# Second stage's transposes and router products strewn into its main product, rescaled x1 as the output's base, and expert results added into the output

**Profile.** The page is one execution under the profiler, slowest core; times in us unless marked ns, Lnnn a source line. Parts: engine busy times, 40 slices in busy tenths (PEclk is TensorE's granted clock), DMA queues, the critical chain, the costliest instruction groups (busy, mean ns, idle before and its releaser), DMA issues. The chain is left out here.

```text
span 1926.1 us, 26655 instructions
## 1 busy us (share of the span) xinstructions
PE 1783.5 (93%) x8000; PEld 1457.0 (76%) x8001; DVE 801.0 (42%) x1210; ACT 598.6 (31%) x692; POOL 788.0 (41%) x890
## 2 busy tenths in 40 slices
PE   6999999999999999999999999994999758887993
PEld 5888888888888788878888888883777647666883
DVE  8853420000102454444553545444666465244441
ACT  2311111111112343334443344433433124243330
POOL 0007777767775565654332333330000003444221
PEclk9999999999999999999999999996888759998997
DMA  5223333322223666665665676667353248797655
GB/s 205 102 99 90 90 90 95 95 82 77 93 93 121 211 216 199 212 198 191 215 225 194 232 249 222 210 224 268 131 191 115 96 163 251 177 262 208 170 130 150
DMA packets 126911, 319.79 MB, mean 166 GB/s; under 512 B 23005, under 2 KB 23380, under 8 KB 126732
## 3 DMA queue, kind: packets, MB, share of 16 engines
q1 hardware_dynamic: 78444, 183.45, 27.2%
q0 software_dynamic: 46928, 132.47, 24.8%
q10 hardware_dynamic: 1440, 2.62, 0.4%
HBM read 226.92 MB, written 96.49 MB: 168 GB/s over the span
## 5 line engine op out<-in xcount | busy, mean ns | idle before, releaser
L751 PE MATMUL ps_y<-w_hi,xT_lo 128*128 128x512 f32 x1600 | 628.8, 393 | 8.1 <-DVE w_lo L557 2.5
L753 PE MATMUL ps_y<-w_hi,xT_hi 128*128 128x512 f32 x1600 | 625.0, 391 | 0.0
L752 PE MATMUL ps_y<-w_lo,xT_hi 128*128 128x512 f32 x1600 | 624.1, 390 | 0.0
L697 DVE SCALAR_TENSOR_TENSOR msg<-msg,winv,part_hi 128x1024 f32 x176 | 225.6, 1282 | 355.1 <-ACT part_hi L514 355.1
L496 ACT ACTIVATE y_out<-ps_y 128x512 f32<-128x512 f32 x200 | 119.9, 599 | 780.7 <-PE ps_y L753 771.8
L751 PEld LDWEIGHTS ps_y<-w_hi,xT_lo 128*128 128x128 f32 x1600 | 301.0, 188 | 78.1 <-issue 11.1
L753 PEld LDWEIGHTS ps_y<-w_hi,xT_hi 128*128 128x128 f32 x1600 | 300.9, 188 | 63.8
L752 PEld LDWEIGHTS ps_y<-w_lo,xT_hi 128*128 128x128 f32 x1600 | 301.1, 188 | 62.2
L419 POOL DMA_INDIRECT msg<-y_scratch,row_idx x176 | 185.2, 1052 | 338.5 <-PE ps_u L796 300.3
L557 DVE TENSOR_TENSOR w_lo<-w_stage,w_hi 128x1024 fp32r<-128x1024 f32 x80 | 94.4, 1217 | 325.8 <-ACT w_hi L490 325.8
L352 POOL DMA_INDIRECT slot_scratch<-rec_buf,scat_idx x160 | 203.9, 1275 | 62.9 <-issue 44.8
(11 more groups left out here) (243 smaller groups left out, 2070.2 us busy)
## 6 DMA issues: line engine op xcount, KB each, us to landing
y_scratch<-y_out SPq DMA_DIRECT2D x190, 256.0 KB, 2.1
w_stage<-w_all SPq DMA_DIRECT2D x80, 512.0 KB, 5.1
e_stage<-w SPq DMA_DIRECT2D x64, 512.0 KB, 5.3
u_scratch<-u_sb SPq DMA_DIRECT2D x20, 512.0 KB, 3.0
sum_scratch<-x SPq DMA_DIRECT2D x11, 512.0 KB, 3.0
u_sb<-u_scratch SPq DMA_DIRECT2D x10, 512.0 KB, 4.1
u_rows<-u_scratch SPq DMA_DIRECT2D x10, 512.0 KB, 5.0
y_root<-y_scratch SPq DMA_DIRECT2D x10, 512.0 KB, 5.8
```

What stands on the lines that cost most here:

```text
L697: nc.vector.scalar_tensor_tensor(m, m.bitcast(F32), winv[:, ds(g, 1)], part_hi[:, j, :].bitcast(F32), ALU.mult, ALU.subtract)
L751: nc.tensor.matmul(ps_y[:, (half * T + t) % 4, :], lo, w_hi[half][:, k, :], start=(k == 0), stop=False)
L752: nc.tensor.matmul(ps_y[:, (half * T + t) % 4, :], hi, w_lo[half][:, k, :], start=False, stop=False)
L753: i = nc.tensor.matmul(ps_y[:, (half * T + t) % 4, :], hi, w_hi[half][:, k, :], start=False, stop=(k == KT - 1))
```

**Timings so far.**

| what | value |
|---|---|
| median of 3 runs | 1923.17 us |
| profiled execution | 1927.62 us, span 1926.1 us |
| PE busy | 1783.5 us (93%) |
| DVE / ACT / POOL busy | 801.0 / 598.6 / 788.0 us |
| granted TensorE clock, mean | 0.952 |
| DMA | 319.79 MB, mean 166 GB/s |
| chain that ended last: DMA sum_scratch<-y_sb,row_col / DMA sum_scratch<-null | 4% / 3% of the span |

**Reference program.**

```python
# first and second stage
u = xn @ root + bias + sum_r mean_r(xn) @ weight[r]        # xn = layernorm(x)
z = concat([u, xn]) @ w_gate + b_gate
x1 = x + tanh(u) * z + xn * (1 - z)
# third stage
xn2 = layernorm(x1)
probs = softmax(xn2 @ router_w + router_b)                  # 9 columns: 8 experts and the null one
gates = probs kept at the two largest, 0 elsewhere
y[e] = gelu(xn2 @ w1[e]) @ w2[e]
out = x1 + sum_e gates[e] * y[e] + gates[null] * xn2
```

**Patch.** In the second stage the transposes and the router's matmuls are issued one by one behind the three matmuls of each k of `gate`: transposes of u(t + 1) and router matmuls of tile t - 3 in the first half of the columns, transposes of xn2(t - 2) in the second. The gate's result is copied half by half, and one extra store of x1 is dropped. In the third stage the null expert's part is computed from x1 alone: with g the null gate, s the inverse deviation and m the mean, x1 + g * xn2 = (1 + g s) x1 - g s m. ScalarE makes this for the ten tiles before the first chunk and stores them in `out` (`keep_base`); GpSimd's chunk results are added into `out`; the scaling and adding of xn2 and the last copy are gone. Unused lanes of a chunk are given the numbers of distinct tokens that the expert doesn't have, with a gate of zero, where they all had one spare row before; VectorE and TensorE make these numbers.

```diff
-    sum_dram = dram("sum_scratch", [NP + P, D], F32)
+    x1_dram = dram("x1_scratch", [NP, D], F32)
...
-                    sp.dma_start(x1_t[T, :, :], x1[:, (T - 1) % 2, :]).then_inc(g_x1s[T % 2], 16)
-                    sp.wait_ge(g_x1s[0], 16 * (T // 2 + 1))
+                    sp.wait_ge(g_x1s[0], 16 * (T // 2))
...
                     def high_u(t):
                         act.wait_ge(g_ut, t + 1)
                         if t >= 2:
-                            act.wait_ge(g_z, t - 1)
+                            act.wait_ge(g_z, 2 * (t - 1))
                         nc.scalar.activation(uT_hi[:, t % 2, :], ps_tu[:, :, :].rearrange("p a n -> p (a n)"), ACT.Copy).then_inc(g_uhi, 1)
 
-                    def copy_z(t):
-                        act.wait_ge(g_z, t + 1)
+                    def copy_z(t, h):
+                        act.wait_ge(g_z, 2 * t + h + 1)
                         if t >= 1:
                             act.wait_ge(g_dve, 2 * t - 1)
-                        nc.scalar.activation(z_sb[:, :], ps_z[:, :, :].rearrange("p a n -> p (a n)"), ACT.Copy).then_inc(g_zc, 1)
+                        nc.scalar.activation(z_sb[:, h * H:(h + 1) * H], ps_z[:, h, :], ACT.Copy).then_inc(g_zc, 1)
 
                     def copy_n2(t):
                         act.wait_ge(g_n2t, t + 1)
                     high_u(0)
                     act.wait_ge(g_par[0], 48)
                     nc.scalar.activation(rows_hi[:, :], rows[:, :], ACT.Copy).then_inc(g_rhi, 1)
-                    wg_high(0)
-                    high_u(1)
-                    for k in range(1, KT):
+                    for k in range(KT):
                         wg_high(k)
                     act.wait_ge(g_cst, 3)
                     tanh(0)
                     norm(0)
                     for t in range(T):
+                        if t >= 1:
+                            copy_z(t - 1, 1)
+                            tanh(t)
+                            norm(t)
                         if t + 1 < T:
-                            tanh(t + 1)
-                            norm(t + 1)
-                        copy_z(t)
-                        if t >= 1:
-                            copy_n2(t - 1)
-                        if t + 2 < T:
-                            high_u(t + 2)
+                            high_u(t + 1)
+                        copy_z(t, 0)
+                        if t >= 2:
+                            copy_n2(t - 2)
+                    copy_z(T - 1, 1)
+                    copy_n2(T - 2)
                     copy_n2(T - 1)
 
...
-                        dve.wait_ge(g_zc, t + 1)
+                        dve.wait_ge(g_zc, 2 * t + 2)
...
                             i = nc.vector.bn_stats(bst2[:, h, :], x1[:, b, h * H:(h + 1) * H])
+                        if t + 2 < T:
+                            low_u(t + 2)
...
-                    wg_low(0)
-                    low_u(1)
-                    for i in range(1, KT):
+                    for i in range(KT):
                         wg_low(i)
                     make_u(2)
                     difference(0)
+                    low_u(1)
                     for t in range(T):
                         add_z(t)
-                        if t + 2 < T:
-                            low_u(t + 2)
                         update(t)
                         if t + 3 < T:
                             make_u(t + 3)
...
-                    def turn_u(t):
-                        pe.wait_ge(g_u, t + 1)
-                        if t >= 1:
-                            pe.wait_ge(g_ulo, t)
-                        for k in range(KT):
-                            m = nc.tensor.transpose(ps_tu[:, k // 4, (k % 4) * P:(k % 4 + 1) * P], u_sb[:, t % 4, k * P:(k + 1) * P], ident[:, :])
-                        m.then_inc(g_ut, 1)
+                    def turn_u(t, k):
+                        if k == 0:
+                            pe.wait_ge(g_u, t + 1)
+                            if t >= 1:
+                                pe.wait_ge(g_ulo, t)
+                        m = nc.tensor.transpose(ps_tu[:, k // 4, (k % 4) * P:(k % 4 + 1) * P], u_sb[:, t % 4, k * P:(k + 1) * P], ident[:, :])
+                        if k == KT - 1:
+                            m.then_inc(g_ut, 1)
+
+                    def turn_n2(t, k):
+                        if k == 0:
+                            pe.wait_ge(g_xn2, t + 1)
+                            if t >= 1:
+                                pe.wait_ge(g_n2c, t)
+                        m = nc.tensor.transpose(ps_tn[:, k // 4, (k % 4) * P:(k % 4 + 1) * P], xn2[:, t % 2, k * P:(k + 1) * P], ident[:, :])
+                        if k == KT - 1:
+                            m.then_inc(g_n2t, 1)
+
+                    def router(t, k):
+                        o = ps_log[:, 0, t * NX1:(t + 1) * NX1]
+                        if k == 0:
+                            pe.wait_ge(g_n2c, t + 1)
+                            nc.tensor.matmul(o, pick[:, 2, :], rows[:, 0:NX1], start=True, stop=False)
+                        m = nc.tensor.matmul(o, xn2T[:, k * P:(k + 1) * P], rw[:, k, :], start=False, stop=(k == KT - 1))
+                        if k == KT - 1:
+                            m.then_inc(g_log, 1)
 
                     def gate(t):
                         pe.wait_ge(g_ulo, t + 1)
-                        if t >= 1:
-                            pe.wait_ge(g_zc, t)
                         for h in range(2):
                             w = slice(h * H, (h + 1) * H)
+                            if t >= 1:
+                                pe.wait_ge(g_zc, 2 * t - 1 + h)
                             nc.tensor.matmul(ps_z[:, h, :], pick_z[:, :], rows_z[:, w], start=True, stop=False)
                             for k in range(KT):
                                 if t == 0 and h == 0:
...
                                 nc.tensor.matmul(ps_z[:, h, :], uT_lo[:, t % 2, c], wg_hi[:, k, w], start=False, stop=False)
                                 nc.tensor.matmul(ps_z[:, h, :], uT_hi[:, t % 2, c], wg_lo[:, k, w], start=False, stop=False)
                                 m = nc.tensor.matmul(ps_z[:, h, :], uT_hi[:, t % 2, c], wg_hi[:, k, w], start=False, stop=(k == KT - 1))
-                        m.then_inc(g_z, 1)
-
-                    def turn_n2(t):
-                        pe.wait_ge(g_xn2, t + 1)
-                        if t >= 1:
-                            pe.wait_ge(g_n2c, t)
+                                if k == KT - 1:
+                                    m.then_inc(g_z, 1)
+                                if h == 0 and t + 1 < T:
+                                    turn_u(t + 1, k)
+                                if h == 0 and t >= 3:
+                                    router(t - 3, k)
+                                if h == 1 and t >= 2:
+                                    turn_n2(t - 2, k)
+
+                    def each(stage, t):
                         for k in range(KT):
-                            m = nc.tensor.transpose(ps_tn[:, k // 4, (k % 4) * P:(k % 4 + 1) * P], xn2[:, t % 2, k * P:(k + 1) * P], ident[:, :])
-                        m.then_inc(g_n2t, 1)
-
-                    def router(t):
-                        pe.wait_ge(g_n2c, t + 1)
-                        o = ps_log[:, 0, t * NX1:(t + 1) * NX1]
-                        nc.tensor.matmul(o, pick[:, 2, :], rows[:, 0:NX1], start=True, stop=False)
-                        for k in range(KT):
-                            m = nc.tensor.matmul(o, xn2T[:, k * P:(k + 1) * P], rw[:, k, :], start=False, stop=(k == KT - 1))
-                        m.then_inc(g_log, 1)
-
-                    turn_u(0)
-                    turn_u(1)
+                            stage(t, k)
+
+                    each(turn_u, 0)
                     pe.wait_ge(g_cst, 6)
                     pe.wait_ge(g_rlo, 1)
                     pe.wait_ge(g_par[1], 16)
                     for t in range(T):
                         gate(t)
-                        if t >= 1:
-                            turn_n2(t - 1)
-                        if t + 2 < T:
-                            turn_u(t + 2)
-                        if t >= 1:
-                            router(t - 1)
-                    turn_n2(T - 1)
-                    router(T - 1)
+                    each(router, T - 3)
+                    for t in (T - 2, T - 1):
+                        each(turn_n2, t)
+                        each(router, t)
...
-            null_gate = sb(ph, "null_gate", [P, 2], F32)
-            null = sb(ph, "null", [P, 2, D], F32)
+            null = sb(ph, "null", [P, 2, T], F32)
+            base_late = sb(ph, "base_late", [P, 2, D], F32)
             e_stage = sb(ph, "e_stage", [P, 4, D], F32)
             w1_hi = [sb(ph, f"w1_hi{i}", [P, KT, F], F32R) for i in range(2)]
             w1_lo = [sb(ph, f"w1_lo{i}", [P, KT, F], F32R) for i in range(2)]
-            w2_hi = [sb(ph, f"w2_hi{i}", [P, FK, D], F32R) for i in range(2)]
```

(157 more changed lines are left out.)

**After the run.** Faster: a run takes 3.7% less time than it did.

| | before | after |
|---|---|---|
| median, runs | 1924.60 us (1922.12 to 1928.16), 4 | 1854.62 us (1852.45 to 1857.74), 4 |
| ratio, 95% interval | | 0.963 (0.9611 to 0.9649) |
| span of the profiled execution | 1926.1 us | 1850.7 us |
| granted TensorE clock, mean | 0.952 | 0.972 |
| DMA | 319.79 MB | 314.13 MB |

The kernel is 3.7% faster. The 75.4 us between the two spans fall into four stretches, cut at instructions that both kernels have. "Router read" is VectorE's first reduction of the logits, "hidden block" the transposes of a chunk's hidden values, of which there are 22.

The account below looks back on a forecast made before the run. TensorE, at a reduced clock, was taken to pace the second stage and GpSimd's chain of adds the third stage's first chunks. Sum: 1923 - 13 - 37 - 17 + 6 = 1862 us, range 1845 to 1884.

Parts of the forecast that it names:

- The chunks: Third stage: GpSimd's chain of adds paces the first chunks; ten to eleven chunks at 12.3 instead of about 15.9 us, gaining 37 us.
- The forecast's rival: Third stage: DMA queues set the slow chunks, only the copy's 17 us come back, 1949 us; chance of slower 0.02.
- The second stage: Second stage: TensorE's clock rises from 0.88 to near 1, some weight loads are hidden better; gain 13 us.
- half a microsecond: Second stage: loss expected from the later copy of the gate's result, half a microsecond.
- The last copy: End of the third stage: the copy to the output goes after the last chunk's add lands near 1908; gain 17 us.
- The base: Start of the third stage: ten ScalarE passes, mostly hidden, and 10.5 MB of loads and stores beside first weights; cost 6 us.

**Why the prediction was right, and where its terms were off.**

The kernel went from 1924.60 to 1854.62 us, and 1862 us had been forecast, within 1845 to 1884. The main cause of the gain is that the null expert's part left the third stage's chunks: taken out of the kernel before, with nothing else changed, it let the 21 steps of the chunks fall from 301.4 to 258.0 us and the kernel from 1921.33 to 1881.42 us. The changed kernel computes that part from x1 ahead of the chunks and its 21 steps take 258.9 us. The second cause is the second stage: changed alone, it brought the kernel from 1923.27 to 1904.89 us.

- **The chunks, forecast 37 us, measured 42.5.** The claim was that GpSimd's chain of adds paces the first chunks and TensorE would pace them without it, at 12.3 us. The second half holds: TensorE is busy 50.0 of 50 us there after the change. The first half is too narrow. With the null adds taken out of that chain and their bytes and GpSimd's instructions kept, only 12.1 us of the 43.4 went, and the kernel's median fell by 7.0 us. With the bytes cut from 128 rows to one, another 17.9 us went, and the last 13.4 us went with all that was left: GpSimd's scaling (3.0 us a tile), copies and issues, and transfers of one row. In the slowest step of that run the scaling lay hidden under a chunk's add that took 9.89 us to land, so GpSimd's time is a cause by exclusion and not one that was shown. The order of adds, the traffic and the rest each held a part; which of them is charged with what depends on the order of taking away. The forecast's rival, that the DMA queues paced the chunks, was right in part, but its consequence was not: after the change the null part's traffic beside the chunks is gone as well. That the term came near is therefore partly luck: the order of the adds, from which it was worked out, is worth about 12 us, and the change took the rest away too. The size was low because ten to eleven slow chunks of 15.9 us were assumed; the nine slow steps of before took 154.0 us (1626.08 to 1780.12), 17.1 us each.
- **The second stage, forecast 13 us, measured 26.5 us in the traces and 18 us by itself.** The claim was that TensorE, busy nearly all the time, loses time only by its clock. That is right, but it is not all of the gain. With this stage's change alone the kernel took 1904.89 us beside 1923.27 us (ratio 0.9907, 0.9876 to 0.9939). Of the 26.5 us, 2.4 lay ahead of the stage, the first three tiles gained 10.5 (62.2 to 51.7), the next six 14.8 (113.3 to 98.5), and 1.1 were lost from the last tile's start to the router read (32.8 to 33.8), where half a microsecond had been charged.

  The six tiles are the clock and not better hidden weight loads: before, 113.3 us at a mean clock of 0.86 stand for 15.9 us of missing clock (113.3 x 0.14). In other traces of the old second stage 5 of 24 tiles kept the full clock, or 0.99 of it, and took 16.45 to 16.61 us with all their small matmuls in a block, where a strewn tile takes 16.42 us. Those traces took 108.0 to 110.4 us for the six tiles, so the trace of before used here overstates the gain.

  The first three tiles were not in the forecast. In the second and third, 37.1 us at a clock of 0.91 became 27.5 us at 1.00: the clock is some 3 us of it (37.1 x 0.09), and 125 matmul records stand where 169 did, because the transposes of xn2 and the router's matmuls now come two and three tiles late and land in the end of the stage, where TensorE waits anyway (busy 28.9 of 34.1 us there, 24.2 of 32.9 before). No run changed this lag alone; the variant with all small matmuls in one block keeps the lag and the short start (51.5 us). The forecast's error was to take 12% of 150 us, less a discount, and nothing for this shift of work.

  As to what the engine did before the clock fell: with the router's 9-column matmuls of a tile in one block of 2 us the clock of the six tiles was 0.95 and the time 1860.30 us, while the transposes in blocks of 1 us left it at 1.00 and 1853.18 us on the same chip. A block of all of them gave 0.92 and brought back about 10 us (ratio 0.9684 against 0.963).
- **The last copy, forecast 17 us, measured 12.9.** The copy itself was priced rightly; two small things were left out. From the issue of the last add the old kernel took 24.7 us (1901.38 to 1926.1), the new one 10.4 (1840.28 to 1850.7), which is 14.3 us: the copy and its issue, 17.8 us (1908.27 to 1926.1), less what the end itself takes, since the new execution runs on for 4.2 us after its add has landed (6.2 us) and the old one ended 0.4 us behind its copy. Five other traces agree: 24.6 and 25.2 us from that issue to the end with the copy, 10.4 to 10.5 us without. And the last chunk's second product ran partly at the lower clock (0.86 on the mean from 1828 to 1840 us), so that the last add was issued 12.2 us behind the last hidden block in place of 10.8.
- **The base, charged 6 us, measured 6.6.** The ten ScalarE passes took 1.66 us each with their wait and issue and ended 3 us ahead of the copy of the first chunk's rows (1553.2, 1556.6); what was paid for was above all the first gather, which landed in 9.54 us beside the base's stores and a load of weights in place of 4.30; another 1.2 us lie between the router read and its issue (30.8 us in place of 29.5). The Trainium skill, on the page "DMA: Bandwidth & Descriptors", section "Issuing engines are not separate DMA queues", says that DMAs started by ScalarE, SyncE or GpSimd run on the same 16 DMA engines and interleave. The traces agree: beside stores issued by ScalarE a gather issued by GpSimd took 9.1 to 9.5 us in four traces, and 4.3 to 4.6 us in six without them.

By the pair of traces the four terms add to 75.4 us, where 61 us were forecast; the medians lie 70.0 us apart. The difference is the pair itself: before's traced execution took 1927.62 us, 3.0 above its median, and after's 1852.45 us, 2.2 below. Of the four terms two were forecast too small, one too large and one about right, so that the errors partly cancelled. The pieces as measured one by one, 39.9 us for the null part and 18.4 us for the second stage by medians, 14.3 us for the copy and 6.6 us lost for the base by traces, make 66.0 of the 70.0 us; the other 4 us are not accounted for, and are as much as the medians of before differ between chips (1921.33 to 1925.61 us).

**What to carry to other kernels.**

When an engine off the main path runs a side job beside each step, ask for its serial waits, its bytes and its instructions at once: taking only the serial waits away here won some 12 of 43 us, taking the job out won all. When TensorE is always busy but its clock reads under 1, look at what it is busy with: here, strewing the router's short matmuls among long ones kept the clock, and strewing the transposes won nothing. Small work that can come a few tiles late is cheap where the engine waits anyway, at the end of a stage. A last pass over the output can be saved by writing its base first and adding into it, and the base's transfers are then paid where they stand: here they were beside the first gather, which took 5.2 us longer.

**What the runs showed of the hardware.**

- The granted clock fell behind stretches in which TensorE was busy: in the tile of before shown above the longest idle moment between the last gate matmul and the next tile's was 0.29 us, and that tile began at 1.2 GHz. The Trainium skill, page "TensorE: Matmul & The Clock Gate", section "HAM oscillation — how this bites in real kernels", explains the clock's fall in the kernel it describes by idle gaps in which TensorE waits for a DMA. The second stage's tiles shown here have no such gap and fall all the same, and the measurement decides.
- The clock fell behind the router's 18 matmuls of 9 columns in a block of 2 us in four of seven tiles, and behind eight transposes in a block of 1 us in none of the six tiles read. Behind the old block of both it fell in 25 of 30 tiles over five traces. At full clock a tile took 16.4 to 16.5 us, at a clock of 0.83 19.4 to 19.6 us.
- An indirect add of 128 rows of 4 KB landed in 6.3 us, and in 8.7 us with a second add and a load in flight; a gather of the same size in 5.5 and 8.3 us, and in 9.1 to 9.5 us beside plain stores. Loads of weights were in flight in all of these.
- After its last indirect add had landed the execution ran on for 4.2 us, after a last plain copy issued by SyncE for 0.4 us.
